# Inverting 128x128 blocks in five doubling levels instead of six, with the correction summed in the bank of its first product

## The edit

LEVELS goes from 6 to 5: the doubling ends at blocks of 64, and the steps of level 5 (y, p and turn for both halves) leave all three lists. The correction's sum no longer forms R Z0 again: the product in the bank of once stays, and Z's other three products are added to it in that bank once ScalarE has copied it out. The step Z has no bank of its own; once's bank is freed by the eviction of Z. Two sets of semaphores order this. In the middle list nothing else moves; once 2 moves to bank 3. FIRST and LAST are ordered anew throughout.

```diff
-LEVELS = 6
+LEVELS = 5
...
-    (1, "y", (5, 0)), (1, "p", (3, 1)), (2, "tap", 2), (2, "sq1", 1),
-    (0, "weigh", 0), (2, "tok", 0), (2, "tok", 1), (1, "turn", (4, 0)),
...
+    (1, "p", (3, 1)), (2, "tap", 2), (2, "sq1", 1), (0, "weigh", 0),
+    (2, "tok", 0), (2, "tok", 1), (1, "turn", (4, 0)), (0, "z", 0),
...
-    (1, "res", 0), (0, "high", 3), (0, "op", 0), (2, "proj", 0),
-    (1, "once", 0), (1, "p", (5, 1)), (2, "tap", 0), (1, "res", 1),
-    (0, "op", 1), (0, "low", 2), (0, "low", 3), (1, "turn", (5, 1)),
-    (1, "res", 2), (1, "Z", 0), (1, "once", 2), (1, "kd", 1),
-    (2, "silu", 0), (1, "aL", 3), (0, "op", 2), (2, "decay", 1),
-    (0, "op", 3),
+    (1, "res", 0), (0, "high", 3), (0, "op", 0), (2, "proj", 0),
+    (1, "once", 0), (2, "tap", 0), (1, "res", 1), (0, "op", 1),
+    (0, "low", 2), (0, "low", 3), (1, "res", 2), (1, "Z", 0),
+    (1, "once", 2), (1, "kd", 1), (2, "silu", 0), (1, "aL", 3),
+    (0, "op", 2), (2, "decay", 1), (0, "op", 3),
...
 BANK = {
...
-    ("once", 0): 2, ("p", (5, 1)): 5, ("res", 1): 7, ("op", 1): 6, ("turn", (5, 1)): 5,
-    ("res", 2): 4, ("Z", 0): 3, ("once", 2): 5, ("op", 2): 2, ("decay", 1): 5,
-    ("op", 3): 7,
+    ("v", (0, 0)): 5, ("res", 0): 3, ("op", 0): 4, ("once", 0): 2, ("res", 1): 7,
+    ("op", 1): 6, ("res", 2): 4, ("once", 2): 3, ("op", 2): 2, ("decay", 1): 5,
+    ("op", 3): 7,
...
@@ -378,6 +368,7 @@
     free = {b: sem(f"bank{b}_free") for b in range(2, 8)}
     proj_full, tap0_done, tap_done, silu_done, sq_done, rs_ready = map(sem, (
         "proj_full", "tap0_done", "tap_done", "silu_done", "sq_done", "rs_ready"))
+    once_ready, z_full = ([sem(f"{name}{g}") for g in range(4)] for name in ("once_ready", "z_full"))
     scaled = sem("scaled")
     unit_ready = sem("unit_ready")
     ss_ready, rs_sum = sem("ss_ready"), sem("rs_sum")
@@ -658,20 +649,21 @@
             is_free(pe, n, ("turn", (LEVELS - 1, g // 2)), taking=("once", g))
             out = take(n, "once", g)
             for j in range(4):
-                last = mm(out[:, j * P:(j + 1) * P], res0[:, g, j], Z0[:, 4 * g + j], start=True, stop=True)
+                last = mm(out[:, j * P:(j + 1) * P], res0[:, g, j], Z0[:, 4 * g + j], start=(j == 0), stop=True,
+                          skip_group_check=True)
             filled(last, "once", g)
 
         def finish_z(n, par, g):
 
-            is_free(pe, n, ("res", g), ("once", g), taking=("Z", g))
-            out = take(n, "Z", g)
+            pe.wait_ge(once_ready[g], n + 1)
+            is_free(pe, n, ("res", g))
+            out = at_bank("once", g)
             for j in range(4):
                 u, at = 4 * g + j, slice(j * P, (j + 1) * P)
-                mm(out[:, at], res0[:, g, j], once[:, g % 2, j], start=True, stop=False)
-                mm(out[:, at], res1[:, g, j], Z0[:, u], start=False, stop=False)
-                mm(out[:, at], res0[:, g, j], Z0[:, u], start=False, stop=False)
-                last = mm(out[:, at], ident16[:], Z0[:, u], start=False, stop=True)
-            filled(last, "Z", g)
+                mm(out[:, at], res0[:, g, j], once[:, g % 2, j], start=False, stop=False, skip_group_check=True)
+                mm(out[:, at], res1[:, g, j], Z0[:, u], start=False, stop=False, skip_group_check=True)
+                last = mm(out[:, at], ident16[:], Z0[:, u], start=False, stop=True, skip_group_check=True)
+            last.then_inc(z_full[g], 1)
 
         def z(n, par, i):
             if i == 0:
@@ -707,7 +699,7 @@
         def solve(n, par, c):
             needs = [("ks", c)] if c else [("v", (r, h)) for r in range(R) for h in range(2)]
             if c % 2 == 0:
-                needs += [("Z", c // 2), ("Z", 2 + c // 2)]
+                needs += [("once", c // 2), ("once", 2 + c // 2)]
             is_free(pe, n, *needs, taking=("solve", c))
             out = take(n, "solve", c)
             for b, r, u, at in seqs(c):
@@ -868,7 +860,10 @@
             do(aH[:, 4 * g:4 * g + 4], aT[:, g % 2], ACT.Copy).then_inc(aH_ready, 1)
 
         def turn_start(n, par, h):
-            is_full(act, n, ("x0", h), ("Z", 2 * h, 1), ("Z", 2 * h + 1, 1))
+            is_full(act, n, ("x0", h))
+            if after(n, 1):
+                act.wait_ge(z_full[2 * h], n)
+                act.wait_ge(z_full[2 * h + 1], n)
             freed(do(Z0[:, 8 * h:8 * h + 8], half16(at_bank("x0", h)), ACT.Copy), "x0", h)
 
         def turn_level(n, par, lh):
@@ -881,16 +876,23 @@
             freed(do(dst, src, ACT.Copy), "turn", lh)
 
         def residual(n, par, g):
-            is_full(act, n, ("res", g), ("Z", g, 1))
+            is_full(act, n, ("res", g))
+            if after(n, 1):
+                act.wait_ge(z_full[g], n)
             do(res0[:, g], quads(at_bank("res", g)), ACT.Copy, scale=-1.0).then_inc(res_high, 1)
 
         def apply_once(n, par, g):
-            is_full(act, n, ("once", g), ("Z", g - 2) if g >= 2 else ("Z", g + 2, 1))
-            freed(do(once[:, g % 2], quads(at_bank("once", g)), ACT.Copy), "once", g)
+            is_full(act, n, ("once", g))
+            if g >= 2:
+                act.wait_ge(z_full[g - 2], n + 1)
+            elif after(n, 1):
+                act.wait_ge(z_full[g + 2], n)
+            do(once[:, g % 2], quads(at_bank("once", g)), ACT.Copy).then_inc(once_ready[g], 1)
 
         def finish_z(n, par, g):
-            is_full(act, n, ("Z", g), ("solve", 2 * (g % 2) + 1, 1))
-            freed(do(Z[:, 4 * g:4 * g + 4], quads(at_bank("Z", g)), ACT.Copy), "Z", g)
+            act.wait_ge(z_full[g], n + 1)
+            is_full(act, n, ("solve", 2 * (g % 2) + 1, 1))
+            freed(do(Z[:, 4 * g:4 * g + 4], quads(at_bank("once", g)), ACT.Copy), "once", g)
 
         def z(n, par, i):
             is_full(act, n, ("z", i))
```

More of the change, by code:

```diff
@@ L67 @@
     (0, "sqo", 3), (1, "turn", (2, 1)), (1, "norm", 0), (2, "proj", 2),
-    (1, "y", (5, 0)), (1, "p", (3, 1)), (2, "tap", 2), (2, "sq1", 1),
-    (0, "weigh", 0), (2, "tok", 0), (2, "tok", 1), (1, "turn", (4, 0)),
[5 rows of a table removed]
-    (1, "turn", (4, 1)), (1, "turn", (5, 0)), (2, "silu", 3), (2, "v", (0, 0)),
-    (0, "weigh", 2), (0, "weigh", 3), (0, "high", 2), (1, "y", (5, 1)),
-    (1, "res", 0), (0, "high", 3), (0, "op", 0), (2, "proj", 0),
-    (1, "once", 0), (1, "p", (5, 1)), (2, "tap", 0), (1, "res", 1),
@@ L79 @@
-    (0, "op", 1), (0, "low", 2), (0, "low", 3), (1, "turn", (5, 1)),
-    (1, "res", 2), (1, "Z", 0), (1, "once", 2), (1, "kd", 1),
-    (2, "silu", 0), (1, "aL", 3), (0, "op", 2), (2, "decay", 1),
-    (0, "op", 3),
+    (1, "p", (3, 1)), (2, "tap", 2), (2, "sq1", 1), (0, "weigh", 0),
+    (2, "tok", 0), (2, "tok", 1), (1, "turn", (4, 0)), (0, "z", 0),
+    (0, "z", 1), (2, "silu", 2), (0, "high", 0), (0, "z", 2),
+    (0, "low", 0), (0, "low", 1), (0, "oT", 3), (1, "y", (4, 1)),
+    (0, "weigh", 1), (1, "turn", (3, 1)), (2, "proj", 3), (1, "p", (4, 1)),
@@ new lines @@
+    (0, "high", 1), (2, "kT", 0), (0, "z", 3), (2, "kT", 1),
+    (2, "v", (0, 1)), (2, "tap", 3), (1, "turn", (4, 1)), (2, "silu", 3),
+    (2, "v", (0, 0)), (0, "weigh", 2), (0, "weigh", 3), (0, "high", 2),
+    (1, "res", 0), (0, "high", 3), (0, "op", 0), (2, "proj", 0),
+    (1, "once", 0), (2, "tap", 0), (1, "res", 1), (0, "op", 1),
+    (0, "low", 2), (0, "low", 3), (1, "res", 2), (1, "Z", 0),
+    (1, "once", 2), (1, "kd", 1), (2, "silu", 0), (1, "aL", 3),
+    (0, "op", 2), (2, "decay", 1), (0, "op", 3),
@@ L83 @@
 ]
 BANK = {
[11 rows of a table removed]
-    ("solve", 3): 7, ("turn", (3, 0)): 3, ("decay", 0): 4, ("y", (3, 1)): 2, ("pdl", 3): 7,
-    ("p", (4, 0)): 6, ("turn", (2, 1)): 5, ("norm", 0): 3, ("y", (5, 0)): 4, ("p", (3, 1)): 7,
-    ("tok", 0): 6, ("tok", 1): 5, ("turn", (4, 0)): 2, ("z", 0): 3, ("z", 1): 4,
[1 row of a table removed]
[10 rows of a table added]
+    ("p", (2, 1)): 5, ("y", (4, 0)): 6, ("solve", 3): 7, ("turn", (3, 0)): 3, ("decay", 0): 4,
+    ("y", (3, 1)): 2, ("pdl", 3): 7, ("p", (4, 0)): 6, ("turn", (2, 1)): 5, ("norm", 0): 3,
+    ("p", (3, 1)): 7, ("tok", 0): 6, ("tok", 1): 5, ("turn", (4, 0)): 2, ("z", 0): 3,
@@ L101 @@
+    ("z", 1): 4, ("z", 2): 7, ("y", (4, 1)): 2, ("turn", (3, 1)): 4, ("p", (4, 1)): 6,
     ("kT", 0): 5, ("z", 3): 4, ("kT", 1): 3, ("v", (0, 1)): 7, ("turn", (4, 1)): 2,
[1 row of a table removed]
-    ("once", 0): 2, ("p", (5, 1)): 5, ("res", 1): 7, ("op", 1): 6, ("turn", (5, 1)): 5,
-    ("res", 2): 4, ("Z", 0): 3, ("once", 2): 5, ("op", 2): 2, ("decay", 1): 5,
+    ("v", (0, 0)): 5, ("res", 0): 3, ("op", 0): 4, ("once", 0): 2, ("res", 1): 7,
+    ("op", 1): 6, ("res", 2): 4, ("once", 2): 3, ("op", 2): 2, ("decay", 1): 5,
@@ L105 @@
     ("op", 3): 7,
 }
-GATE_BANKS = (3, 2)
+GATE_BANKS = (4, 2)
 FIRST = [
[L111 to L117, removed]
[14 rows of a table removed]
[L132 to L138, removed]
[4 rows of a table removed]
[L143 to L146, removed]
[10 rows of a table removed]
-    (0, "pdl", 1), (1, "aL", 1), (1, "turn", (0, 0)), (0, "sqo", 0),
```

(128 more changed lines are left out.)

## The computation

```python
def step(Sst, inp):
    q_t, k_t, v_t, g_t, beta_t = inp
    Sst = Sst * jnp.exp(g_t)[..., None, None]
    kv = jnp.einsum('bhk,bhkv->bhv', k_t, Sst)
    delta = (v_t - kv) * beta_t[..., None]
    Sst = Sst + k_t[..., None] * delta[:, :, None, :]
    o = jnp.einsum('bhk,bhkv->bhv', q_t, Sst)
    return (Sst, o)
...
x = _layernorm(x + _L0_attn_ref(x, ...), axis=-1)
x = _layernorm(x + _L0_ffn_ref(x, ...), axis=-1)
```

## The kernel as it stood

| what | value |
|---|---|
| median of 3 runs | 1480.05 us (1477.65 to 1481.19) |
| the profiled execution's own time | 1480.46 us |
| its span in the profile | 1478.7 us, mean granted TensorE clock 0.982 |
| TensorE busy over the span | 1410.5 us (95%) |
| VectorE busy | 1126.5 us (76%) |
| ScalarE busy | 1066.4 us (72%) |
| GpSimd busy | 698.0 us (47%) |
| one pair to the next in the middle (the qs product of 526.64 to that of 592.02 in the chain of waits) | 65.38 us |

### Profiler output for the unedited kernel

One profiled execution on the slowest core, in us unless ns is written; L12 is line 12 of the kernel. 1 busy time (PEld: TensorE's weight loads), 2 busy tenths in 40 slices (PEclk: granted clock), 3 DMA queues, 4 the chain that ended last, 5 costly groups with the idle time before them and its releaser, 6 DMA issues.

```text
span 1478.7 us, 38193 instructions
## 1 busy us (share of the span) xinstructions
PE 1410.5 (95%) x15004; PEld 1137.3 (77%) x15004; DVE 1126.5 (76%) x1991; ACT 1066.4 (72%) x2146; POOL 698.0 (47%) x619
## 2 busy tenths in 40 slices
PE   5689999999999999999999999999997999999996
PEld 3468888897988889888888888888884566767666
DVE  5688999999999999999999999999856622312215
ACT  5777888878788888878788887877654656465551
POOL 0544545455554545555555554555315535353440
PEclk9899999999999999999999999999998999999998
DMA  3000202112020211201030211202042111212100
GB/s 117 2 29 2 52 2 59 24 38 37 23 59 2 59 19 42 37 24 39 21 59 9 52 27 34 37 24 37 12 112 47 54 37 40 69 36 72 37 1 29
DMA packets 101000, 55.90 MB, mean 38 GB/s; under 512 B 74573, under 2 KB 93017, under 8 KB 100825
## 3 DMA queue, kind: packets, MB, share of 16 engines
q1 hardware_dynamic: 100824, 53.47, 15.1%
HBM read 35.62 MB, written 1.05 MB: 25 GB/s over the span
## 4 chain that ended last, share of the span: by engine, by line
PE 84%; DVE 7%; issue 3%; POOL 2%; ACT 1%; DMA 1%; POOLq 0%; DVEq 0%; SPq 0%; ACTq 0%
PE bank L1496 11%; PE bank L1479 10%; PE bank L542 10%; PE bank L697 5%; PE bank L743 5%; PE bank L684 4%; PE bank L714 4%; PE bank L732 4%; PE bank L723 3%; PE bank L624 3%; PE bank L632 3%; DVE con L1033 3%; PE bank L640 2%; PE bank L592 2%; PE bank L593 2%
## 5 line engine op out<-in xcount | busy, mean ns | idle before, releaser
L1033 DVE SCALAR_TENSOR_TENSOR con<-bank,taps,con 128x1022 f32<-128x1022 f32 (+2 forms) x192 | 245.3, 1278 | 14.3 <-ACT con L812 9.7
L1818 POOL TENSOR_TENSOR h<-h 128x512 f16<-128x512 f32 x120 | 142.6, 1193 | 159.4 <-ACT h L1596 147.5
L1189 POOL TENSOR_TENSOR gl<-const_sb,gc 128x512 f16<-128x512 f32 x128 | 129.8, 1041 | 139.8 <-DVE gc L1043 88.5
L542 PE MATMUL bank<-x,qkv 128*128 128x512 f16 x768 | 181.6, 387 | 5.9 <-DVE con L1033 5.8
L1595 ACT ACTIVATE h<-bank,b 128x512 f32<-128x512 f32 x120 | 82.5, 688 | 118.9 <-PE bank L1479 115.8
L1479 PE MATMUL bank<-y,w 128*128 128x512 f16 x720 | 163.2, 386 | 1.7 <-ACT h L1596 1.4
L1496 PE MATMUL bank<-w,h 128*128 128x256 f16 x1440 | 159.9, 273 | 0.0
L1496 PEld LDWEIGHTS bank<-w,h 128*128 128x128 f16 x1440 | 140.9, 98 | 18.5
L1224 POOL TENSOR_TENSOR oo<-oo 128x512 f16<-128x512 f32 x64 | 74.5, 1172 | 142.0 <-ACT oo L940 142.0
L1091 DVE TENSOR_TENSOR X<-X,bank 128x512 f16<-128x512 f16 x192 | 129.7, 681 | 13.7 <-PE bank L632 12.2
L1479 PEld LDWEIGHTS bank<-y,w 128*128 128x128 f16 x720 | 70.2, 99 | 90.5 <-ACT h L1596 7.9
(11 more groups left out here) (222 smaller groups left out, 3926.6 us busy)
## 6 DMA issues: line engine op xcount, KB each, us to landing
w<-in_w SPq DMA_DIRECT2D x24, 640.0 KB, 4.5
w_qkv<-in_W_qkvz SPq DMA_DIRECT2D x16, 512.0 KB, 4.2
w_out<-in_W_out SPq DMA_DIRECT2D x16, 256.0 KB, 2.9
w_z<-in_W_qkvz SPq DMA_DIRECT2D x16, 256.0 KB, 2.8
Z<-in_xT SPq DMA_DIRECT2D x2, 512.0 KB, 5.7
y<-in_x SPq DMA_DIRECT2D x1, 1024.0 KB, 8.2
sqo<-oo SPq DMA_TRANSPOSE x64, 3.1
out_dram<-y SPq DMA_DIRECT2D x8, 128.0 KB, 1.8
```

The costliest lines, as they stand in the source:

```text
L542: last = mm(bank[:, b], qkv16[:, w, a, t * P:(t + 1) * P], x16[:, x, a, b * S:(b + 1) * S], start=(a == k == 0), stop=(a == HT - 1 and k = ...
L1033: stt(out=out, in0=bank[:, 0:B, 0:S - k], scalar=taps[:, par, t, TAPS - 1 - k:TAPS - k], in1=out, op0=ALU.mult, op1=ALU.add).then_inc(tap_ ...
L1189: last = tt(gl[:, g % 2, k].rearrange("p (m r) d -> p m r d", m=2), upper.unsqueeze(1).unsqueeze(1).broadcast_to([P, 2, R, P]), gc[:, par, ...
L1818: tt(h16[:, n % 2, 1, t, at], h32[:, k % H32], h16[:, n % 2, 0, t, at], ALU.subtract).then_inc(h_low, 1)
```

## Measured

Faster: a run takes 1.7% less time than it did.

| | median | lowest to highest | runs |
|---|---|---|---|
| before | 1480.34 us | 1477.65 to 1481.19 | 4 |
| changed | 1454.66 us | 1453.01 to 1455.24 | 4 |

The ratio is 0.9828, with a 95% interval of 0.9811 to 0.9845: the change takes 25.7 us off. The profiled execution took 1454.82 us, with a span of 1453.0 us at a mean granted clock of 0.983 (0.982 before, so the clock is no part of the difference).

A forecast was written before the change was run, and what follows sets the result against it. TensorE, busy 99.76 of 100 us, was taken to set the time: 1480 - 36.8 (2.3 us a pair over 16 pairs) + 9 (waits) - 2 (opening and closing) = 1450 us, range 1438 to 1462.

The forecast's parts named there:

- TensorE's work of the sixth level: Per head pair on TensorE: six groups of eight 64-column matmuls go, at 0.23 us each, saving 1.4 us.
- The sum in the bank of the first product (once): In four correction groups on TensorE: each loses four of sixteen matmuls, 0.22 us, saving 0.9 us a pair.
- The wait that was foreseen: In the steady order: op 2 awaits Z 0's eviction from the shared bank, losing 0.6 us per pair, about 9 us.
- VectorE loses the matching four evictions, so it stays behind TensorE: In the steady stretch: VectorE, busy 93.65 of 100 us, loses four evictions and stays behind TensorE at 99.76 us.
- The ends: The rewritten opening and closing orders: one level fewer in their dependency chains, a gain of 2 us.
- The way to a slower end: All four held banks and rewritten ends each cost 0.6 us or more: 2.4 us a pair, about 1484 us; chance 0.04.

## Looking back

### Why the prediction was right on the direction and the size, and which term was off

The forecast was 1450 us in a range of 1438 to 1462; measured were 1454.66 us, 25.7 us less than before where 30 were expected. That is 1.7% against a forecast of 2.0%. If faster means by 2% at least, the forecast itself stood on that line, and a chance of 0.94 for faster and 0.02 for the same was too sure; the direction is clear of noise.

**The main cause is TensorE's work of the sixth level.** TensorE had next to no idle time in the middle of the attention (99.76 us busy of 100), so what is taken from its queue is time. With five levels and the old sum, a middle pair (the distance from one pair of heads to the next) took 63.90 us instead of 65.38: 1.48 us, of which six groups of eight 64-column matmuls, starting 0.23 us apart, are 1.40 us. The forecast took that term from the starts of the groups, not from the lengths shown for them (0.40 us), and it held.

**The sum in the bank of the first product (once) gave nothing in the middle, with the banks as the change assigns them.** It saves 16 matmuls, 0.89 us a pair, and the forecast counted 0.3 of that as left over. Alone, in the kernel with six levels, it made a pair 0.26 us longer (65.64 us) and the kernel slower, 1484.0 against 1479.8 us; put on top of five levels, it moved a pair from 63.90 to 64.15 us. The held banks and the two waits below are the reason: with two pairs of steps exchanging their banks, the same sum came with 63.13 us.

**The wait that was foreseen came, near its size.** The forecast was that op 2, a group of the output projection whose bank is now held until the corrected Z 0 is evicted, would lose 0.6 us. It lost 0.72 us together with the product before it (once 2), and giving op 2 a bank that had long been free made the pair 0.47 us shorter. The other 0.18 us are once 2's own: Z 0 is four matmuls shorter, and once 2 now awaits ScalarE's eviction of a residual. (0.6 us over 16 pairs is 9.6 us; the forecast's sum used 9.)

**The step that failed was "VectorE loses the matching four evictions, so it stays behind TensorE".** That was read from busy shares of 100 us, 94 against 99.8. In one stretch of each pair, from the next pair's first key products (kk 0) to the product that starts its inversion (st 0), VectorE already ended last before the change: seven instructions in an unbroken row, and st 0 waited for their last one, the eviction of a residual (res 3) from the bank that st 0 takes. TensorE's work there lost 0.45 us, and the stretch stayed at 6.35 us (6.36 before). None of the four evictions that VectorE lost lies in it. With st 0 moved to a bank that ScalarE empties, a pair fell by 0.55 us; with both banks exchanged it fell to 63.13 us, 2.25 us below the kernel before, and the time to 1444.1 us. So the loss was 0.72 and 0.44 us per pair where one term of 0.6 was forecast. Over the twelve middle periods the forecast comes to 20.9 us, and 15.6 were measured.

**The ends.** Outside the twelve middle periods the forecast comes to 9.0 us (four pairs at 1.74 us and 2 us for the rewritten lists); measured were 10.05 us, 2.46 us in the opening and 7.59 us in the closing. So the ends made up 1.1 us of what the middle fell short. How much of their 10 us is the missing level, the shared bank or the new order was not taken apart: with the old sum under the new lists the two ends were 8.2 us longer, at least in part because once 2 then sat in a bank that the next sum of gates (decay 1) wants: that step waited 2.0 and 2.4 us for it.

**The way to a slower end** was that all four held banks, and the new ends, would cost a wait of 0.6 us or more each, and the time be about 1484 us (2.4 us over 16 pairs gives 1481.6 by itself; the rest would have to come from the ends). In the middle only one of the four did, that of Z 0, whose bank's next user follows two steps later; the next users of the others come later in the list.

### What to carry to other kernels

In this kernel work removed from an engine that was busy without a gap was worth its issue spacing, but only in stretches where no other engine's row of instructions ended last: measure such a stretch from the product that starts the row to the step that waits for it, not by shares over a long window. A product kept in its bank for a later sum turns a free bank into a held one; look up which step takes that bank next, and move that step to another bank before counting the saved matmuls. Two exchanges of bank numbers gave 10.6 us here, with no work removed.

### What the runs showed of the hardware

One thing was unexpected in its exactness: with the granted clock at 1.00 (2.4 GHz), matmuls that each load weights of their own followed one another at 0.23 us for eight of 64 columns, 29 ns each, and at 0.056 us for one of 128 columns (28 in a row from 560.00 to 561.57 us in the kernel before). The Trainium skill, page "TensorE: Matmul & The Clock Gate", section "Wait — 56ns, not 53.3ns?", gives columns / 2.4 GHz + 2.5 ns, from which an estimate for the two comes to 29 and 56 ns: the trace agrees. The section "Back-to-back issue gap" of that page says that a stream with a weight load to each matmul sustains about 81 ns at 128 columns; here 56 ns were sustained with one, so the measurement decides against it.

The view of who waited for whom showed less than was lost: it lists 0.36 us for op 2 and 0.57 us for st 0, where the starts of the matmuls give 0.72 us (with once 2, the product before it) and 0.73 us. Of the 0.35 us from Z 1's last start to st 0 in the kernel before it listed nothing.
